# A guard taken as a maximum over pairs, and two stage borders of a three-layer kernel interleaved

### What is the reference?

```python
x = x + layernorm(attention(layernorm(x)))           # global, causal, one head, 8 x 1024 x 128
x = x + layernorm(local_stack(layernorm(x)))         # two layers of:
def _layer(x, ...):
    q, k, v = split(shift_token(x) @ wqkv)           # 8 heads of 64
    q, k = l2norm(q) * qs, l2norm(k) * ksc           # l2norm: t / clip(norm(t), 1e-12)
    q, k = rotary_xpos(q, k)
    x = x + local_attention(q, k, v) @ wo            # windows of 64 that look one window back
    h = layernorm(shift_token(x)) * lg + lb
    a, g = split(h @ w1 + b1)
    return x + (a * gelu(g)) @ w2 + b2
```

### Which lines change?

Three edits in one. The guard against a zero norm is no longer a maximum with a constant in place: the sums go into every second element of a tile `sums` whose other elements hold the constant, and a reduction takes the maximum of each pair. The rotation tables and the hi and lo halves of the first layer's QKV weight are made in parts in the last two sequences of the global layer, tile 0's transpose and halves in its last tile, and the last sums and normalizations of the global layer move into slots -1 and 0 of the first local layer. The loads of the first feed-forward group go out at tile 40, its statistics, normalization, transposes and up products in slots 63 to 65, in other PSUM banks; the split of the feed-forward weight moves from slot 1 to slot 6.

```diff
-REGION = 13824
+REGION = 14848
+        sums = sb("sums", [P, 2 * HEADS, 2])
+        def up_banks(g, m):
+            return ((0, 1), (6, 3), (4, 5))[m] if g == 0 else (2 + m, 5 + m)
 # SyncE
+            load_ff_weights(0)
-                sp.wait_ge(S["stream"], 2 * l + 1)
-                load_ff_weights(l)
...
-                sp.wait_ge(S["ss_ok"], (l + 1) * TILES)
-                shifted_group(l, 0, 0)
-                shifted_group(l, 0, 1)
+                    if t == 40:
+                        sp.wait_ge(S["updated"], l * TILES + 4 * GT)
+                        shifted_group(l, 0, 0)
+                        shifted_group(l, 0, 1)
+                    if l and t == 2:
+                        sp.wait_ge(S["stream"], 2 * l + 1)
+                        load_ff_weights(l)
 # GpSimd
+            pool.memset(sums[:], NORM_MIN2)
...
+                    if l == 0 and t == 0:
+                        slot_norms(SLOTS - 1, 1, SLOTS - 3)
 # ScalarE
+            def first_h():
+                act.wait_ge(S["xt_ps"], 1)
+                A(hT_hi[:, 0, :], bank(7, P), ACT.Copy).then_inc(S["h_hi"], 1)
...
+                    if t == TILES:
+                        act.wait_ge(S["wf_ld"], DMA * WF_LOADS * (l + 1))
+                        hT_evac(0)
...
+                gelus(0, (0,))
+                ot_evac(TILES - 1)
...
+                gelus(0, (1, 2))
 # VectorE
+            def table_part(i):
+                V.tensor_tensor(tab[:, i], base[:, i], qks[:], ALU.mult).then_inc(S["tab_part"], 1)
+            def weights_part(i):
+                c = slice((i % 3) * INNER, (i % 3 + 1) * INNER)
+                if i < 3:
+                    V.tensor_copy(w_qkv_hi[:, c], w_qkv[:, c]).then_inc(S["w_part"], 1)
+                else:
+                    dve.wait_ge(S["w_part"], i - 2)
+                    V.tensor_tensor(w_qkv_lo[:, c], w_qkv[:, c], w_qkv_hi[:, c].bitcast(f32), ALU.subtract).then_inc(S["w_part"], 1)
+            def first_low():
+                dve.wait_ge(S["h_hi"], 1)
+                V.tensor_tensor(hT_lo[:, 0, :], bank(7, P), hT_hi[:, 0, :].bitcast(f32), ALU.subtract).then_inc(S["h_t"], 1)
...
+                    if bt == BATCH - 2:
+                        table_part(i)
+                    if bt == BATCH - 1 and i < 6:
+                        weights_part(i)
...
+            def last_sums():
+                for k in (3, 2):
+                    x1_sum(B1, TPB - k, T - k)
...
+                slot_aggr(T + 1, 1, (O, N, Y), T + 2)
+            def last_norms():
+                dve.wait_ge(S["ln_rs"], T + 2)
+                for k, at in ((3, Y), (2, N), (1, O)):
+                    slot_apply(yt_(B1, TPB - k), xt_(B1, TPB - k), 1, at).then_inc(S["a_y"], 1)
...
-                    V.tensor_reduce(ss[:, t % 2, :], sq.rearrange("p (h d) -> p h d", d=DH), AX.X, ALU.add).then_inc(S["ss_sum"], 1)
+                    V.tensor_reduce(sums[:, :, 0], sq.rearrange("p (h d) -> p h d", d=DH), AX.X, ALU.add).then_inc(S["ss_sum"], 1)
                     dve.wait_ge(S["ss_sum"], G + 1)
-                    V.tensor_scalar(ss[:, t % 2, :], ss[:, t % 2, :], NORM_MIN2, None, ALU.max).then_inc(S["ss_ok"], 1)
+                    V.tensor_reduce(ss[:, t % 2, :], sums[:], AX.X, ALU.max).then_inc(S["ss_ok"], 1)
...
+                    if t == TILES - 1:
+                        group_stats(0, 0)
-                    if here(t + 1):
+                    if here(t + 1) and l + t + 1:
                         h_low(t + 1)
...
-                    if t == TILES + 1:
-                        group_norm(0, 0)
+                    if t == TILES:
+                        group_low(0)
...
+                    if l == 0 and t == -1:
+                        last_sums()
+                    if l == 0 and t == 0:
+                        last_norms()
-                    if t == 1:
+                    if t == 6:
                         ff_weights()
                     if t == TILES - 1:
-                        group_stats(0, 0)
+                        group_norm(0, 0)
 # TensorE
+                    if last and i == TPB - 1:
+                        pe.wait_ge(*h_loaded(0, 0, 0))
+                        tr(bank(7, P), h_in[:, 0, :], ident[:]).then_inc(S["xt_ps"], 1)
...
-                pe.wait_ge(S["wa_lo"], l + 1)
+                pe.wait_ge(*((S["wa_lo"], l + 1) if l else (S["w_part"], 6)))
...
+                    if t == TILES + 1:
+                        pe.wait_ge(S["k_t"], (l + 1) * TILES)
+                        up(0, (1,))
                     if here(t - 2):
                         values(t - 2)
+                    if t == TILES + 1:
+                        up(0, (2,))
                     if here(t + 2):
                         qkv(t + 2, 1)
                         qkv(t + 2, 0)
+                    if t == TILES:
+                        pe.wait_ge(S["wf_lo"], l + 1)
+                        up(0, (0,))
                     if here(t - 1):
                         turn_probs(t - 1, 0)
+                    if t == TILES - 1:
+                        turn_h(0, 0)
...
-                turn_h(0, 0, first=True)
-                project(TILES - 1)
...
-                gslot(0, 0, first=True)
+                turn_h(1, 1)
+                project(TILES - 1)
```

More of the change, by code:

```diff
@@ L117, in build_program @@
         hT_lo = sb("hT_lo", [P, 2, P], f32r)
-        h_in = part(2, DIM)
+        part(2 * DIM)
         sq = part(2 * INNER)
@@ L131, in build_program @@
         ss = sb("ss", [P, 2, 2 * HEADS])
+        sums = sb("sums", [P, 2 * HEADS, 2])
         rr = sb("rr", [P, 2 * HEADS])
         q_nrm = part(INNER)
+        h_in = part(2, DIM)
         wnegmax = sb("wnegmax", [P, HEADS])
         wrowsum = sb("wrowsum", [P, 2, HEADS])
-        used[0] = 2 * DIM
         hc = part(2, GT, DIM)
+        used[0] = 2 * DIM + 2 * GT * DIM
         hid_tail = part(2, GT * P)
@@ L172, in build_program @@
         turned = (5, 2)
-        names = """consts iota0 h_go w_in_ld wa_ld wf_ld x_ld zeroed n_step n_mv n_rstd ln_step ln_mv ln_rs x1_step a_xn ch_ps
+        names = """consts iota0 h_go w_in_ld tab_part w_part wa_ld wf_ld x_ld zeroed n_step n_mv n_rstd ln_step ln_mv ln_rs x1_step a_xn ch_ps
             ch_a ch_v a_sc a_nm a_exp a_pt a_pt_a a_pt_v a_pv a_o a_oap a_bcol dve_step pool_step stream h_ld0
@@ L418, in _ @@
                     slot_norms(2 * p + u, u, 2 * p + u - 2)
-            for s in (SLOTS - 2, SLOTS - 1):
-                slot_norms(s, s % 2, min(s - 2, TILES))
+            slot_norms(SLOTS - 2, 0, SLOTS - 4)
             for l in range(0, DEPTH):
@@ L546, in first_attention @@
                     A(pT[:, 0:n], bank(4, n), ACT.Copy).then_inc(S["a_pt_a"], 1)
+                    if last and i == TPB - 1:
+                        first_h()
                     if not last and i < 6:
@@ L566, in _ @@
             first_attention(BATCH - 1, 1, last=True)
-            for t in (TILES - 2, TILES - 1):
-                o_apply(t, t % TPB, t + 2)
+            o_apply(TILES - 2, TPB - 2, TILES)
             for l in range(0, DEPTH):
@@ L632, in slot @@
                         exps(t - 1, 0)
-                    if here(t + 2):
+                    if here(t + 2) and l + t + 2:
                         h_evac(t + 2)
@@ L646, in slot @@
                         ot_evac(t - 2)
-                for t in range(-2, TILES + 2):
-                    slot(t)
                 def hT_evac(g):
                     act.wait_ge(S["c_t_ps"], l * GROUPS + g + 1)
-                    A(hcT, bank(2), ACT.Identity, bias=ln_cols[:, 1:2], scale=ln_cols[:, 0:1]).then_inc(S["c_hT"], 1)
+                    A(hcT, bank(2 if g else 0), ACT.Identity, bias=ln_cols[:, 1:2], scale=ln_cols[:, 0:1]).then_inc(S["c_hT"], 1)
                     act.wait_ge(S["c_hT"], l * GROUPS + g + 1)
@@ L660, in gelus @@
                         act.wait_ge(S["c_g_ps"], NB * (l * GROUPS + g) + m + 1)
[L661 to L665, removed]
+                        A(gel[0:n, m, :], bank(up_banks(g, m)[1])[0:n], ACT.Gelu, bias=b_1[0:n, 1, m:m + 1]).then_inc(S["c_gel"], 1)
                 def final_apply(g, tiles=range(GT)):
@@ L679, in group_norm @@
                     last.then_inc(S["c_hn"], 1)
+                for t in range(-2, TILES + 2):
+                    slot(t)
+                    if l == 0 and t == -2:
+                        o_apply(TILES - 1, TPB - 1, TILES + 1)
+                gelus(0, (0,))
+                ot_evac(TILES - 1)
                 if l == DEPTH - 1:
                     group_norm(1)
-                for g in range(0, GROUPS):
-                    if g:
-                        hT_evac(g)
+                gelus(0, (1, 2))
+                for g in range(1, GROUPS):
+                    hT_evac(g)
                     if l == DEPTH - 1 and g + 1 < GROUPS and g:
@@ L857, in _ @@
                 first_attention(2 * p + 1, 1)
+            dve.wait_ge(S["a_y"], 2 * TPB)
+            dve.sem_inc(S["h_go"], 1)
```

(95 more changed lines are left out.)

### Where does the old version spend its time?

How to read it: one execution, slowest core, us unless ns; L and a number is a source line. 1 busy time by engine, 2 the same in 40 slices (tenths; PEclk the granted TensorE clock), 3 DMA queues, 4 the chain that set the end, 5 groups by cost and what they waited for, 6 DMA issues and landing times.

```text
span 1600.8 us, 44412 instructions
## 1 busy us (share of the span) xinstructions
PE 1471.2 (92%) x15904; PEld 1195.4 (75%) x15904; DVE 1360.7 (85%) x3272; ACT 1236.8 (77%) x3857; POOL 1024.7 (64%) x1012
## 2 busy tenths in 40 slices
PE   5999995899999999999699979999999999996997
PEld 3776763688888888888578858888888887874886
DVE  4787866999999999999567779999999999984776
ACT  3666662799999999999644449999999999984786
POOL 4344345788888888888321168888888888871455
PEclk9999997999999999999899979999999999997999
DMA  5000001111111122111111211211211111111132
GB/s 164 5 1 1 1 1 22 39 44 43 43 43 44 43 46 45 44 43 42 37 31 40 53 32 43 46 43 44 46 44 43 44 43 44 44 37 33 41 73 74
DMA packets 125817, 66.09 MB, mean 41 GB/s; under 512 B 89460, under 2 KB 108832, under 8 KB 125600
## 3 DMA queue, kind: packets, MB, share of 16 engines
q1 hardware_dynamic: 125600, 63.24, 17.1%
HBM read 8.92 MB, written 4.19 MB: 8 GB/s over the span
## 4 chain that ended last, share of the span: by engine, by line
PE 39%; DVE 36%; issue 16%; ACT 7%; POOL 1%; ACTq 0%; POOLq 0%; DVEq 0%
DVE wnegmax L939 10%; DVE ss L913 9%; DVE region L923 9%; PE PS L1102 7%; PE PS L1349 5%; PE PS L1104 5%; PE PS L1167 5%; ACT region L583 5%; PE PS L1103 5%; PE PS L1140 4%; PE PS L1155 2%; PE PS L1123 2%; DVE hT_lo L905 2%; DVE region L934 2%; DVE ys L957 2%
## 5 line engine op out<-in xcount | busy, mean ns | idle before, releaser
L448 POOL TENSOR_TENSOR rr<-ss,half_neg 128x16 f32<-128x16 f32 x128 | 372.7, 2912 | 173.4 <-DVE region L934 173.0
L600 ACT ACTIVATE region<-PS,wnegmax 128x128 f32<-128x128 f32 x1024 | 364.7, 383 | 15.5 <-DVE wnegmax L939 1.6
L426 POOL TENSOR_TENSOR region<-region 128x512 f32<-128x512 f32 x256 | 323.4, 1284 | 33.1 <-DVE region L923 33.1
L923 DVE TENSOR_TENSOR region<-PS,tab 128x1024 f32<-128x1024 f32 x256 | 312.1, 1219 | 30.2 <-ACT region L583 16.4
L600 ACT ACTIVATION_READ_ACCUMULATOR region<-PS,wnegmax 128x1 f32 x1024 | 228.3, 223 | 0.0
L1102 PE MATMUL PS<-w_qkv_hi,hT_hi 128*128 128x512 f32 x384 | 179.9, 468 | 26.7 <-DVE hT_lo L905 14.8
L583 ACT ACTIVATE region<-PS 128x512 f32<-128x512 f32 x256 | 154.0, 601 | 53.7 <-PE PS L1104 53.5
L950 DVE TENSOR_TENSOR region<-region,PS 128x512 f32<-128x512 f32 x256 | 175.9, 687 | 8.8
L939 DVE TENSOR_REDUCE wnegmax<-PS 128x4 f32<-128x512 f32 x256 | 173.6, 679 | 10.1 <-PE PS L1274 10.1
L1234 PE MATMUL PS<-ident,region 128*128 128x128 f32 x1024 | 156.6, 276 | 19.2 <-DVE region L950 17.4
L615 ACT ACTIVATE region<-PS 128x512 f32<-128x512 f32 x256 | 156.6, 612 | 22.2 <-PE PS L1234 22.2
(11 more groups left out here) (129 smaller groups left out, 3287.1 us busy)
## 6 DMA issues: line engine op xcount, KB each, us to landing
region<-region SPq DMA_DIRECT2D x254, 128.0 KB, 2.3
xs<-in_L_attn_x SPq DMA_DIRECT2D x8, 512.0 KB, 4.0
region<-ys SPq DMA_DIRECT2D x128, 32.0 KB, 1.7
region<-ys SPq DMA_DIRECT2D x32, 128.0 KB
out<-ys SPq DMA_DIRECT2D x16, 256.0 KB, 2.3
region<-ys SPq DMA_DIRECT2D x128, 28.0 KB, 1.8
region<-ys SPq DMA_DIRECT2D x32, 112.0 KB
region<-ys SPq DMA_DIRECT2D x128, 3.8 KB, 1.9
```

The lines of the kernel that those rows point to most:

```text
L426: return pool.tensor_tensor(halves(rsum[:, s * INNER:(s + 1) * INNER]), halves(terms[:, s, 0, :]), halves(terms[:, s, 1, :])[:, :, ::-1, : ...
L448: pool.tensor_tensor(rr[:], ss[:, t % 2, :], half_neg[:], ALU.pow).then_inc(S["rr_ok"], 1)
L600: last = A(wprob[:, r, g, :], bank(3 + r, P, g * P), ACT.Exp, bias=wnegmax[:, h:h + 1], accum_out=wrowsum[:, u, 4 * r + g:4 * r + g + 1])
L923: V.tensor_tensor(terms[:, s].rearrange("p a (h d) -> p a h d", d=DH), bank(s).rearrange("p (h d) -> p h d", d=DH).unsqueeze(1).broadcast_ ...
```

### What were the times without the change?

| | |
|---|---|
| time, median of 3 (lowest to highest) | 1601.89 us (1600.43 to 1602.56) |
| the profiled execution: time, span | 1602.58 us, 1600.8 us |
| mean granted TensorE clock, share of full speed | 0.971 |
| busy over the span: TensorE, VectorE, ScalarE, GpSimd | 92%, 85%, 77%, 64% |
| 420 to 460 us (steady local tiles): TensorE, VectorE, ScalarE, GpSimd busy | 38.71, 38.90, 36.56, 32.53 us of 40 |
| 60 to 240 us (global layer): TensorE, VectorE, ScalarE, GpSimd busy | 175.70, 135.04, 120.64, 73.00 us of 180 |
| the guard (L915), 128 of them: shortest, median, longest | 174, 432, 549 ns |

### Did it help?

Faster: a run takes 4.0% less time than it did.

The changed kernel takes 1537.08 us (median of 4, 1534.42 to 1538.16) against 1601.49 us (1600.43 to 1602.56): ratio 0.9595, 95% interval 0.9579 to 0.9612, 64.4 us less. The forecast was 1552 us, 1530 to 1577.

A forecast was written before the change was run, and what follows sets the result against it. The prediction took VectorE's serial loop, guard included, to bound the steady tiles, with TensorE's idle time as cap. Its savings of 17 + 5 + 28 = 50 us took 1601.9 to 1552 us, range 1530 to 1577.

The forecast's parts named there:

- three savings: Guard in the steady tiles 17 us, global to first local border 5, ends of the two local layers 28.
- two terms: The guard in the steady tiles, forecast 17 us, and the border of global and first local layer, forecast 5.
- the third: Ends of the two local layers: loads at tile 40 and up products in the drain save 14 us each, 28.
- a subtraction: Steady tile: the new guard, estimated at 0.18 us, saves 0.16 us from start to start, 128 times, 20 us.
- the cut from 20 to 17 us: Steady tiles: TensorE's own idle time of 0.26 us a tile caps the guard's saving, so 17 us counted.
- the allowance: First border: last normalizations run inside the filling of the pipeline, so only 5 of the 12.9 us gap counted.
- two gaps at each end: Local layer ends: VectorE's 7.92 us stand and 9.6 us to the first up product; could give 17, counted 14.
- The way to slower: Drain: up products ahead of the last tiles' transposes wait, stalling 10 us more than gaps save: 1610 us; slower 0.04.

### Why was the prediction right in direction and short by 14 us?

The kernel became 64.4 us faster where 50 were forecast. The forecast was a sum of three savings. Put into the kernel before one at a time, they measured: the new guard 28.1 us (forecast 17), the border of the global and the first local layer 13.3 (forecast 5), the ends of the two local layers 24.2 (forecast 28). So two terms were too small by 11 and 8 us and the third was too large by 4. The largest part comes from the guard, which took 0.43 us a tile while it waited for GpSimd and takes 0.19 us now. That the time of 1537.08 us still lies in the forecast range of 1530 to 1577 us is in part luck, since the errors partly cancel.

**The guard: mechanism on the path as said, saving too small.** The prediction said that in the steady tile VectorE's work is a serial loop which carries the guard. That was right: with the new guard alone the tile fell from 7.886 to 7.645 us. Two steps in the size failed. The first is a subtraction: 0.34 us from the old guard's start to the next reduction, less 0.18 us for the new guard, was a start-to-start time less a duration. The new guard does take 0.19 us, but the next reduction starts 0.11 us after it, so 0.23 us go and not 0.16. The second is the cut from 20 to 17 us. Its ground, a cap by TensorE's idle time of 0.26 us a tile (0.25 by the table), comes to 33 us in 128 tiles and so does not cut 20 to 17; and the cap itself is not one, as it was read from a busy time of 38.71 of 40 us. With the old guard moved behind the first row maximum the tile went to 7.500 us and with no guard at all to 7.480 us, and there TensorE is the whole chain. TensorE's floor was thus about 0.40 us below the old tile (7.886 - 7.480): its busy time of 7.63 us a tile in the kernel before (38.71 us in 40) was longer than a whole tile without the guard, so not all of it was work.

What made the old guard slow, the prediction did not ask. It was not its work: in its old place it took 0.43 us (median) and ended, in 125 of 128 tiles, 0.03 us behind the end of an addition on GpSimd; in the same form, started when GpSimd was done, it took 0.17 us, and the kernel before with that move alone took 1554.67 us against 1599.78. The Trainium skill, "SBUF — State Buffer", section "Who interferes with whom", says that VectorE and GpSimd share a pair of ports which one of them holds for a whole instruction while the other stands, that a tensor_scalar can be of this kind, and that on this chip a tensor_reduce never is. The traces agree in what they can show, which is times and not ports: the new guard takes 185 to 189 ns in all 128 tiles, though in 123 of them an addition runs on GpSimd from its start to its end. The main cause of the steady tile's gain is therefore that the guard no longer waits for GpSimd; the change takes 0.24 us of the 0.40 us that were to be had down to TensorE's floor, since the guard still stands between the sums and the row maxima and costs 0.22 us there.

**The first border: the allowance failed.** The prediction saw TensorE's chain empty for 12.9 us between the last global and the first local product, and took back 7.9 of them because the last sums and normalizations of the global layer move into the filling of the local layer's pipeline. The border alone gave 13.3 us. The step that failed counts this work as a new cost, but in the kernel before it was what filled the gap ahead of tile 0. The chain of waits there:

```profile
254.68 2.08 POOL rstd L407
256.99 0.86 POOL rstd L410
258.15 0.50 ACT region L537
259.36 0.47 DVE st L884 x2
260.32 1.55 POOL rstd L407
262.11 0.86 POOL rstd L410
263.53 0.61 DVE ys L808 x2
264.60 0.76 PE PS L1102
```

In VectorE's order tile 0's low half, which the first local products need, stood behind the last normalizations (L808), and these waited for two rounds of powers on GpSimd. VectorE's rotation table and low half of the weight (2.26 and 1.72 us) ran beside these powers and are not on this chain; TensorE's 10.2 us wait for the low half of the weight held tile 0's transpose, and its products then waited 2.2 us more. What the table and the splits are worth alone was not run. With the border changed, tile 0's products come right behind the last global product, and of the moved work some 4.1 us stand on the chain behind them, not 7.9: 3.3 us of sums and statistics and 0.9 of normalizations. The loads and the split of the feed-forward weight also left the filling of the second layer: its start, where nothing else of this border changed, became 2.5 us shorter. The stretch from tile 0 to tile 56, which took up the split, became 0.9 us longer in each layer.

**The local layers' ends: right in size for the loads, misread for the products.** The prediction counted two gaps at each end. The first, VectorE's stand of 7.9 us ahead of the first feed-forward group's statistics, was on the path: with that group's loads sent at tile 40 and nothing else changed the kernel took 16.5 us less, 8.2 a layer on average (7.4 and 10.0 in the two traces, from tile 56 to the first down product). The second, 9.6 us from the last tile's projection to "the first up product" at 811.31 us, was misread: that product was the second group's. TensorE in the kernel before, in the timeline:

```profile
800.51 1.16 PE L1280 MATMUL PS<-w_o,region 128*128 128x128 f32 x8 [2.08 <-ACT region L619]
802.13 0.79 PE L1102 MATMUL PS<-hcT_hi,w_hi 128*128 128x512 f32 x1 [0.47 <-DVEq L1015]
...
807.50 0.39 PE L1104 MATMUL PS<-hcT_hi,w_lo 128*85 128x512 f32 x1
808.42 0.63 PE L1319 MATMUL PS<-ident,region 128*128 128x128 f32 x4 [0.54 <-DVE region L1020]
811.31 0.50 PE L1102 MATMUL PS<-hcT_hi,w_hi 128*128 128x512 f32 x1 [2.26 <-DVE hcT_lo L1003]
```

The first group's products began 0.47 us after the last projection, and ran beside the second group's normalization, which was the chain. After the change TensorE stands for 3.81 us at this place. In exchange the drain, with the first group's products and statistics added, is 3.9 us longer in the first layer than with the early loads alone. So the interleaving beyond the loads brought 7.7 us in both layers together, not the 12 that the forecast counted (28 less 2 x 7.9).

**A part that the prediction did not count: TensorE's clock.** In the kernel before TensorE was busy for 2.0 of the 7.9 us of VectorE's stand at the first layer's end, and its granted clock was 0.50, the lower of its two levels, in the 6.3 us behind the stand. With the early loads alone TensorE was busy for 6.6 of the 8.1 us at the place of the stand, with a granted clock of 1.00, and the clock was 0.92 in the 9.4 us behind it. The mean granted clock over the whole kernel was 0.971 to 0.975 before, about the same with the new guard alone (0.974 to 0.977), 0.979 with the first border alone, 0.980 to 0.983 with the early loads or the end of the local layers alone, and 0.984 to 0.988 after the change. By the two levels that is an estimated 80 to 93 us at the lower level before and 37 to 49 us after. So some of what the borders gave may be clock; how much, no run separates.

**The way to slower did not come about.** The prediction feared that the up products, put ahead of the last tiles' transposes in TensorE's order, would stall the drain by more than the gaps give while TensorE bounds the steady tiles. The drain did become longer, by 3.9 us in the first layer with the up products and the added statistics together; but 7.0 us were won behind it, and TensorE did not bound the steady tiles.

### What carries over to other kernels?

A short instruction on VectorE that takes more than twice its shortest time wants a look at what GpSimd does when it ends; another place in the order can be worth more than another form (45.1 against 28.1 us here). An engine that shows 97% busy can still have 5% in hand (a tile of 7.886 us against 7.480), and a run without the suspected instruction shows its floor. Before a gap in a chain is counted as idle time, the engine's own timeline tells what runs in it; and before moved work is counted as a new cost, the chain of waits tells whether it fills the old gap.

### What did the runs show of the hardware?

A tensor_scalar of 16 elements a partition took 0.17 us alone and 0.43 us (median) beside an addition on GpSimd, with its end 0.03 us behind the addition's end. Behind the 1.21 us sums a reduction that does not depend on them started 0.08 us before they ended; one that waits for their result started 0.03 us after the end (1.24 us from start to start instead of 1.13). TensorE stood at half of full clock (granted 0.50, the lower of its two levels) from 256 to 266 us of the changed kernel, after it had stood without work since 253.3; its products came 0.43 us apart there and 0.23 us apart from 276 us on, when the granted clock was 1.00 again. The moved old guard together with the two borders was not tried; what it would give is open.
